# Inputs laid out by partition on the host for a two-layer graph network

### What does this kernel compute?

```python
# x: (8, 2048, 256) f32, adj: (2048, 2048) i32, 4 heads of 64
# layer 0
q, k, v = x @ Wq.T + bq, x @ Wk.T + bk, x @ Wv.T + bv
scores = clip(einsum('bhnd,bhjcd->bhnjc', q, kc) / sqrt(64), -10, 10)   # chunks of 256 keys
attn = softmax(where(adj == 0, -10, scores))                            # within each chunk
out = (sum over chunks of attn @ vc) @ Wo.T + bo + x
x = layernorm(x + layernorm(out) * gamma + beta)
# layer 1
q = x @ W; e = leaky_relu(e_src[:, :, None] + e_dst[:, None, :], 0.2)
h = elu(softmax(where(adj > 0, e, -9e15)) @ q)
x = layernorm(x + h)
```

### Which lines change?

The host now writes three things in the order in which the partitions read them. Each adjacency piece is one array of 128 partitions x 1024 words, so a partition reads one run of 4 KB where it read two of 2 KB. The transposed input is one array per step, also 4 KB per partition. Wk and Wq get one row per partition (both halves of the rows, 2 KB) with that partition's bias words behind it: 2 for keys, 4 for queries (repeated for both halves of the partitions). The three small bias transfers are gone, and the waits for them are now waits for Wk and Wq. bv and Wv are loaded as before.

```diff
-        wq_in = sb("wq_in", [P, FC, F], F32)
+        wq_in = sb("wq_in", [P, FC * F + H], F32)
-        wkT = sb("wkT", [P, FC, F], F32)
+        wk_in = sb("wk_in", [P, FC * F + PAIRS], F32)
-        bq = sb("bq", [P, H], F32)
-        bk = sb("bk", [P, PAIRS], F32)
...
         def bias(m):
-            return bk[:, m:m + 1] if m < PAIRS else bq[:, m - PAIRS:m - PAIRS + 1]
+            at = FC * F + (m if m < PAIRS else m - PAIRS)
+            return (wk_in if m < PAIRS else wq_in)[:, at:at + 1]
...
-                sp.dma_start(x_in[st % 2][:], xT[:, st * STEP:(st + 1) * STEP].rearrange("(c p) n -> p c n", p=P)
+                sp.dma_start(x_in[st % 2][:], xT[st].rearrange("p (c n) -> p c n", c=FC)
...
-                rows = adjT[r * PIECE * P:(r + 1) * PIECE * P, g * QG:(g + 1) * QG]
-                sp.dma_start(adj_in[n % A_RING][:], rows.rearrange("(t p) q -> p t q", p=P)
+                sp.dma_start(adj_in[n % A_RING][:], adjT[n].rearrange("p (t q) -> p t q", t=PIECE)
...
-            sp.dma_start(wkT[:], w["Wk"].rearrange("(c p) f -> p c f", p=P)).then_inc(k_loaded, DMA)
+            sp.dma_start(wk_in[:], w["Wk"]).then_inc(k_loaded, DMA)
             load_x(0)
             load_adj(0)
-            with nc.allow_non_contiguous_dma(reason="small bias columns"):
-                sp.dma_start(bk[:], w["bk"].rearrange("(c p) -> p c", p=P)).then_inc(rows_loaded, DMA)
-                for half in range(2):
-                    sp.dma_start(bq[half * DH:(half + 1) * DH], w["bq"].rearrange("(h d) -> d h", d=DH)
-                                 ).then_inc(rows_loaded, DMA)
             sp.dma_start(bv[:], w["bv"].partition_broadcast(P)).then_inc(rows_loaded, DMA)
             sp.dma_start(wvT[:], w["Wv"].rearrange("(c p) f -> p c f", p=P)).then_inc(v_loaded, DMA)
             load_adj(1)
-            sp.dma_start(wq_in[:], w["Wq"].rearrange("(c p) f -> p c f", p=P)).then_inc(q_loaded, DMA)
+            sp.dma_start(wq_in[:], w["Wq"]).then_inc(q_loaded, DMA)
...
         # scalar block
-            act.wait_ge(rows_loaded, 4 * DMA)
+            act.wait_ge(k_loaded, DMA)
             for st in range(STEPS):
                 for m in range(MATS):
+                    if st == 0 and m == PAIRS:
+                        act.wait_ge(q_loaded, DMA)
...
         # vector block
                     if slot == 0:
                         dve.wait_ge(constants_ready, 1)
-                        dve.wait_ge(rows_loaded, 4 * DMA)
+                        dve.wait_ge(rows_loaded, DMA)
+                        dve.wait_ge(k_loaded, DMA)
                         take_low(st, m)
+                        dve.wait_ge(q_loaded, DMA)
```

More of the change, by code:

```diff
@@ L207, in weights @@
             if m < PAIRS:
-                return wkT[:, fc, m * P:(m + 1) * P]
+                return wk_in[:, fc * F + m * P:fc * F + (m + 1) * P]
             h = m - PAIRS
@@ L264, in _ @@
                     load_x(st + 1)
-            sp.wait_ge(rows_loaded, 4 * DMA)
+            sp.wait_ge(rows_loaded, DMA)
         @block.gpsimd
@@ L307, in _ @@
                 for fc in range(FC):
-                    nc.gpsimd.tensor_copy(wqT[:, fc, :, half, :], wq_in[:, fc].rearrange("p (h d) -> p h d", d=DH)
+                    nc.gpsimd.tensor_copy(wqT[:, fc, :, half, :],
+                                          wq_in[:, fc * F:(fc + 1) * F].rearrange("p (h d) -> p h d", d=DH)
                                           ).then_inc(q_doubled, 1)
@@ L1546 @@
     cores = batches.shape[0]
-    shared = {"adjT": np.ascontiguousarray(np.asarray(inputs["adj"]).T)}
+    N = batches.shape[1]
+    turned = np.asarray(inputs["adj"]).T.reshape(N // CHUNK, KT, P, N // QG, QG)
+    shared = {"adjT": np.ascontiguousarray(turned.transpose(3, 0, 2, 1, 4)).reshape(N // QG * (N // CHUNK), P, KT * QG)}
     for short, name in _WEIGHTS.items():
@@ L1550 @@
         shared[f"in_{short}"] = np.ascontiguousarray(array.T if short in TURNED else array)
-    per_core = [{"in_x": batches[core], "xT": np.ascontiguousarray(batches[core].T), **shared} for core in range(cores)]
+    for short in ("Wk", "Wq"):
+        rows = shared[f"in_{short}"].reshape(FC, P, F).transpose(1, 0, 2).reshape(P, FC * F)
+        bias = np.asarray(inputs[_WEIGHTS["b" + short[1]]])
+        columns = bias.reshape(PAIRS, P).T if short == "Wk" else np.tile(bias.reshape(H, DH).T, (2, 1))
+        shared[f"in_{short}"] = np.ascontiguousarray(np.concatenate([rows, columns], axis=1))
+        del shared[f"in_b{short[1]}"]
+    steps = [np.ascontiguousarray(batch.T.reshape(FC, P, N // QG, QG).transpose(2, 1, 0, 3)).reshape(N // QG, P, FC * QG)
+             for batch in batches]
+    per_core = [{"in_x": batches[core], "xT": steps[core], **shared} for core in range(cores)]
     nc = bacc.Bacc("TRN2", target_bir_lowering=False, num_devices=1)
@@ L1556 @@
     out = nc.dram_tensor("out", aps["in_x"].shape, F32, kind="ExternalOutput").ap()
-    program(nc, aps["in_x"], aps["xT"], aps["adjT"], {short: aps[f"in_{short}"] for short in _WEIGHTS}, out)
+    program(nc, aps["in_x"], aps["xT"], aps["adjT"], {short: aps[f"in_{short}"] for short in _WEIGHTS if f"in_{short}" in aps}, out)
     r = run_bass_kernel_spmd(nc, per_core, core_ids=list(range(cores)))
```

### What does the profiler show before the change?

One profiled execution on the slowest core, in us unless ns is written; L12 is line 12 of the kernel. 1 busy time (PEld: TensorE's weight loads), 2 busy tenths in 40 slices (PEclk: granted clock), 3 DMA queues, 4 the chain that ended last, 5 costly groups with the idle time before them and its releaser, 6 DMA issues. The chain is left out here.

```text
span 534.7 us, 18756 instructions; the slowest of 8 cores (525.4 to 534.7 us)
## 1 busy us (share of the span) xinstructions
PE 473.7 (89%) x8129; PEld 372.0 (70%) x8129; DVE 469.3 (88%) x853; ACT 395.8 (74%) x760; POOL 300.1 (56%) x239
## 2 busy tenths in 40 slices
PE   4799992999999999999999979769489999999990
PEld 1455450577777777777777767548489999999990
DVE  0499998899999999999999977992899999998885
ACT  1133331899999999999999952354899999976934
POOL 1538864899999999999999967651000000000011
PEclk9799996999999999999999989998699999999996
DMA  5999991000000000000700000000202002000004
GB/s 106 288 327 294 311 284 30 1 2 3 2 2 3 1 3 3 2 1 20 217 1 3 3 1 1 0 1 1 83 2 79 9 4 82 5 4 4 6 4 157
DMA packets 19313, 31.44 MB, mean 59 GB/s; under 512 B 3296, under 2 KB 9120, under 8 KB 18848
## 3 DMA queue, kind: packets, MB, share of 16 engines
q1 hardware_dynamic: 18208, 28.15, 17.3%
q0 software_dynamic: 1024, 2.10, 1.4%
HBM read 26.02 MB, written 2.13 MB: 53 GB/s over the span
## 5 line engine op out<-in xcount | busy, mean ns | idle before, releaser
L646 POOL TENSOR_TENSOR attend_rest<-attend_probs 128x1024 f16<-128x1024 f32 (+1 forms) x128 | 211.0, 1680 | 13.4 <-ACT attend_probs L570 13.4
L595 DVE SCALAR_TENSOR_TENSOR attend_probs<-attend_s_ps,layer_clip_mask 128x1024 f32<-128x1024 f32 x128 | 156.6, 1225 | 13.5 <-PE attend_s_ps L529 13.5
L570 ACT ACTIVATE attend_probs<-attend_probs 128x1024 f32<-128x1024 f32 x128 | 143.9, 1124 | 13.2 <-DVE attend_probs L595 13.0
L529 PE MATMUL attend_s_ps<-staging_memory,layer_k_parts 128*128 128x512 f16 x512 | 133.1, 384 | 11.0 <-PEq L160 10.4
L1218 PE MATMUL attend_acc<-attend_high,attend_positive 128*128 128x65 bf16 x1024 | 131.8, 195 | 10.0 <-DVE attend_negative L1370 9.9
L1218 PE MATMUL attend_acc<-attend_low,attend_positive 128*128 128x65 f16 x1024 | 131.8, 195 | 0.0
L1218 PE MATMUL attend_acc<-attend_high,attend_negative 128*128 128x65 bf16 x1024 | 131.7, 194 | 0.0
L1218 PE MATMUL attend_acc<-attend_low,attend_negative 128*128 128x65 f16 x1024 | 131.7, 195 | 0.0
L1218 PEld LDWEIGHTS attend_acc<-attend_high,attend_positive 128*128 128x128 fp8e4 x1024 | 101.5, 99 | 11.0 <-issue 9.0
L579 ACT ACTIVATE attend_o_ps<-attend_o_ps,attend_inverse 128x64 f32<-128x64 f32 x448 | 105.6, 350 | 0.0
L1218 PEld LDWEIGHTS attend_acc<-attend_low,attend_negative 128*128 128x128 fp8e4 x1024 | 100.7, 98 | 0.0
(11 more groups left out here) (130 smaller groups left out, 881.1 us busy)
## 6 DMA issues: line engine op xcount, KB each, us to landing
project_adj_in<-adjT SPq DMA_DIRECT2D x32, 512.0 KB, 8.4
project_xT_in<-xT SPq DMA_DIRECT2D x4, 512.0 KB, 7.5
layer_k_parts<-project_k_split POOLq DMA_DIRECT2D x32, 64.0 KB, 6.7
staging_memory<-in_x SPq DMA_DIRECT2D x4, 512.0 KB, 7.8
attend_src_row<-src_rows SPq DMA_DIRECT2D x2, 1024.0 KB, 4.8
out<-staging_memory SPq DMA_DIRECT2D x4, 512.0 KB, 3.0
layer_src_row<-src_rows SPq DMA_DIRECT2D x1, 1024.0 KB, 4.5
project_wkT<-in_Wk SPq DMA_DIRECT2D x1, 256.0 KB, 3.0
```

The source lines that it names most:

```text
L529: mm = nc.tensor.matmul(s_ps[u % S_RING][:, kt, :], l0.k_parts[:, h, keys], l0.q_parts[:, g, h, part], start=part == 0, stop=part == 1)
L570: nc.scalar.activation(probs[u % P_RING][:], probs[u % P_RING][:], ACT.Exp, bias=EXP_BIAS, scale=SCALE).then_inc(probs_ready, 1)
L595: nc.vector.scalar_tensor_tensor(out=probs[u % P_RING][:], in0=s_ps[u % S_RING][:], scalar=-RAW_CLIP, in1=l0.clip_mask[:, KT * j:KT * (j + ...
L646: nc.gpsimd.tensor_tensor(rest[u % P_RING][:, :, start:], words[:, :, start:], halves[:, :, 2 * start + 1::2], ALU.subtract).then_inc(rest ...
```

### What were the times without the change?

| | before |
|---|---|
| device time, median of 3 runs | 538.26 us (534.92 to 542.24) |
| profiled execution: its own time, span of its slowest core | 536.44 us, 534.7 us |
| spans of the 8 cores | 525.4 to 534.7 us |
| busy in the span: TensorE, VectorE, ScalarE, GpSimd | 89%, 88%, 74%, 56% |
| DMA packets over the span | 19313, 31.44 MB |
| of those under 512 B; under 2 KB | 3296; 9120 |
| DMA from 0 to 90 us | 12595 packets, 21.93 MB, mean 244 GB/s |
| adjacency pieces: issues, KB, median from issue to landing | 32, 512.0 KB, 8.4 us |

### What was expected?

The prediction took VectorE to bound most of the projection stage, with its late start movable: 1 us (transposed input) + 3.9 (Wv wait) = 5, plus 1.5 (TensorE clock), 6.5 us off 538.26, giving 531.8 us, range 526.5 to 536.5.

### What happened to the run time?

The edit saved 0.72% of the run time.

The change makes the kernel 0.7% faster: 532.61 us median of 20 runs against 536.67 us for the kernel before, ratio 0.9928 with a 95% interval of 0.9911 to 0.9945. That is 4.1 us, where 6.5 had been forecast. In some executions, of either kernel, some cores show a lower granted clock and the time is longer (542 to 567 us); the ratios and the medians in the table of the experiments leave these out, the two medians of 20 do not (without them 536.53 and 532.55 us).

A forecast was written before the change was run, and what follows sets the result against it.

The forecast's parts named there:

- The bias columns block the queue and Wv comes late: Projection start: single 4-byte bias elements go ahead of Wv; TensorE's 3.94 us wait for Wv goes, counted as 3.9 us.
- The transposed input lands 1 us earlier: Projection start: the transposed input should land about 1 us earlier, counted as 1 us of the gain.
- TensorE without a gap gets its full clock back in the values, worth 1.5 us: Values in the projection stage: TensorE may return to full clock from 0.68, worth up to 3 us, taken as 1.5.
- Wq lands near 11 to 12 us and is doubled in time: Projection start: Wq (2.5 MB) lands near 11 to 12 us and is doubled in time; no gain counted.
- VectorE's first query remainder follows TensorE's queries: Projection start: VectorE's first query remainder, at 26.91 us, comes 2.64 us after TensorE begins the queries at 24.27.
- The start gains 6.5 us: Start of the projection stage: 5 us surely plus 1.5 us from TensorE's clock, 6.5 us in all.
- The 4 KB runs gain nothing: Most of the projection stage: VectorE is saturated and fed, so larger runs per partition in adjacency and transposed input gain nothing.
- All of it is kept: After the start: all 6.5 us stay, since VectorE is saturated to the projection stage's end and later stages only shift.
- The time comes to 531.8 us: Whole kernel: predicted 531.8 us, range 526.5 to 536.5; chance of staying within 2% 0.90.
- An earlier VectorE asks for adjacency too soon, or the bias on Wq delays the first query result, 540 us: Rival, projection stage: the gain is given back and some 2 us added, 540 us; no chance of its own given.

The follow-up runs named there:

- Layout alone: The kernel before with only the adjacency pieces and transposed input in 4 KB runs, the three small bias transfers kept: 537.88 us (534.96 to 540.38), no ratio.

### Why was the prediction right, and where terms of it were wrong?

The main cause of the gain is that 768 four-byte packets no longer stand in the DMA queue at the start. They came from three transfers of bias columns, ahead of bv, Wv, an adjacency piece and Wq. On four of the eight cores of the kernel before they made VectorE late: its first query remainder, the step from which it has work almost without a gap to the stage's end, ran at 24.55 to 26.91 us there and at 18.38 to 19.38 us on the other four. The kernel's time is that of its slowest core, and from attention's first score product to the end every core of the kernel before takes 443.0 to 444.0 us, so the late cores set it. Five numbers show the cause:

- On the slowest of the late cores the DMA moved 10 GB/s from 9 to 12 us, and on an early one 370. Nor is it the time to issue them: the slowest core issues Wv at 5.06 us and has it at 17.93, the early one issues it at 4.80 and has it before 12.39.
- Moving the biases behind the weights' rows, with nothing else changed, brought the first query remainder from 26.9 to 21.9 us on the latest core and from 22.3 to 20.4 in the mean.
- Loading the biases twice pushed it to 28.6 and 25.3.
- Putting the three transfers back into the changed kernel, into tiles that nobody waits for, pushed the mean from 19.4 to 21.3.
- VectorE's first masked score, its first step of attention, comes 5.6 us earlier on the latest core with the whole change (92.6 to 87.0 us), 3.5 us earlier with the biases moved alone, and 2.9 us later again when the transfers are put back.

So the packets account for about 3 of the 5.6 us at the end of the projection stage. The rest comes with the 4 KB runs, or with ScalarE and VectorE no longer waiting for the biases; these weren't told apart. In the kernel's time the split isn't shown: with the transfers put back unread, the ratio to the kernel before was 0.9951 (0.9928 to 0.9973), where the change has 0.9928 (0.9911 to 0.9945), and the kernel with the biases moved alone has no ratio.

Point by point; the numbers of a single core are those of the slowest in each profile:

- *The bias columns block the queue and Wv comes late.* Right: TensorE's wait for Wv fell from 3.94 to 0.50 us. The Trainium skill says of a strided last dimension that it "Lowers to one descriptor per element" (DMA: Bandwidth & Descriptors, Rules for kernel authors); the trace agrees, with 768 packets of 4 bytes. The same page explains slow small descriptors by a fixed cost of each packet (Why small descriptors are slow). Here the measurement differs: a packet took 8 to 9 ns on quick and late cores alike, and the DMA engines of the late one were busy only 0.20 of the time.
- *The transposed input lands 1 us earlier.* Wrong, though the two slowest cores seem to show it: TensorE begins at 6.40 us, not 7.30. Over all eight cores it begins at 6.21 to 7.30 us in the kernel before, 6.74 in the mean, and at 6.04 to 7.14 us in the changed one, 6.65 in the mean. The 0.9 us is the scatter between cores.
- *TensorE without a gap gets its full clock back in the values, worth 1.5 us.* Right in kind, short in size: the granted clock from 15 to 20 us is 1.00 where it was 0.68 (between 2.4 and 1.2 GHz), and the values take 3.72 us where they took 6.50, 2.8 us less.
- *Wq lands near 11 to 12 us and is doubled in time.* Wrong: its doubling on GpSimd begins at 15.40 us, and TensorE waits 0.92 us for it.
- *VectorE's first query remainder follows TensorE's queries.* This holds for the kernel before, where VectorE waits 1.28 us for that result, and it leaves out VectorE's own queue. VectorE had waited 8.50 us for the second adjacency piece, to 19.23 us. After the change the piece is there at 14.68 us, and VectorE works without a gap from there to the remainder at 20.27 us; the same holds, to 0.2 us, on the two other cores that are past 20 us. A still quicker TensorE would have gained nothing there.
- *The start gains 6.5 us.* 26.91 became 20.27, 6.6 us; worst core against worst core it is 6.0 (20.87). That the sum came out is partly luck. The 0.9 us of the transposed input is scatter, the keys took 0.9 us less (5.78 for 6.69) with nobody having forecast it, the wait gave 3.4 us for 3.9 and the values 2.8 for 1.5, and 0.9 us went to the wait for Wq.
- *The 4 KB runs gain nothing.* Wrong at the start, right behind it. Layout alone moved the mean first remainder by 0.3 us, but on top of the bias change by 1.0 (20.4 to 19.4), and the latest masked score by 2.1 (89.1 to 87.0); one execution of each was profiled, and two with the same start differ by up to 0.3 and 0.5 us. From 40 to 50 us VectorE is busy for the whole 10.00 us in both kernels.
- *All of it is kept.* Wrong, and here the forecast gain was lost. VectorE was said to be saturated from its first query remainder on. Once it is earlier it waits 1.95 us for an adjacency piece at 27.87 us, and its first masked score comes 5.8 us earlier (92.60 to 86.84), not 6.6. The time of the kernel gains 4.1. The forecast took one core of one execution for the kernel, and the metric is the slowest of eight.
- *The time comes to 531.8 us.* It came to 532.61, closer than the gains of 6.5 and 4.1 us allow, because the forecast started from 538.26 us, the median of three runs, and the kernel before takes 536.67 us in twenty. This nearness is luck.
- What takes the last 1.5 us or so isn't settled. A collision in attention was a good candidate: the eight cores now load 3.1 MB each closer together, and one of them stands for 2.7 us around 260 us. Spread over attention, these loads no longer stall a core, and the changed kernel takes 531.78 us, ratio 0.9878; but the kernel before gains from it too (0.9949), and the two are still 4.1 us apart. In their profiles the latest cores' first masked scores are 4.7 us apart (92.16 and 87.47), where the first pair had 5.6 between its latest cores (92.60 and 87.00): part of the difference is scatter of the late start from one execution to the next.
- *An earlier VectorE asks for adjacency too soon, or the bias on Wq delays the first query result, 540 us.* The first did occur, for 1.95 us, and was far too small to turn the result. The second did not: ScalarE's first query result waits for TensorE's product (to 19.40 us) and not for Wq.

### What carries over to other kernels?

Transfers of a few hundred elements, one by one, should not stand ahead of large loads in the queue that the first products need: here moving 3 KB of biases out of the way let the latest core start 5.0 us earlier, and putting them back where nobody waited for them made it 2.4 us later. Read every core before a forecast on a multi-core kernel; half of the cores had no late start, and the gain is bounded by how late the slowest is against the others. A difference between two single cores, like the 0.9 us at TensorE's first product here, can be scatter: the eight cores of one execution are spread over 1.1 us there. When a start gets quicker, look also at the next large burst of loads: with it spread no core stalled, and the ratio was 0.9878 for 0.9928 (on different chips, with intervals that touch, and medians only 0.8 us apart). Laying bv out in rows brought the first query remainder forward by 0.6 us in the mean and nothing in the time.

### What did the runs show of the hardware?

- The same 768 packets of 4 bytes took some 2 us on some cores and 5 to 5.5 us on others of the same execution, with 8 to 9 ns for each packet in both. Which cores are late changes with the run: 0, 3, 5 and 6 in one, 3, 4 and 6 in another.
- A 1 KB row read by all 128 partitions also leaves a hole: under 100 GB/s for 1.6 us in the mean, against 0.6 us when each partition has its own copy, the rest being equal.
- TensorE can stand still in the middle of a long stage while packets of the instruction queue are late. Over the profiled executions of all kernels but the one with the bias transfers put back unread, cores with 15 us and more between two 16 KB instruction packets (from 90 to 300 us) took 445.0 to 449.6 us from the first score product to the end, cores with 13 to 15 us 443.2 to 446.5, and cores with less than 13 us 442.5 to 444.5. That the missing instructions are what stops TensorE is inferred from these gaps and from the test with spread loads. The Trainium skill tells of TensorE's instruction memory as a queue refilled in blocks of 16 KB and calls the cost of crossing from one block to the next "mostly hidden" (Runtime: NRT & Kernel Launch, Instruction fetch mechanics); the block size agrees with the trace, the hiding did not hold on core 6 of the changed kernel, where TensorE stood for 2.7 us.
